# Unread extra columns and wide products of ones on TensorE in a patch encoder with delta attention and a 4-bit feed-forward

### Which function is being tuned?

```python
def reference(x, ...):
    h = tokenizer(x)             # 14x14 patch convolution, local attention in windows of 9, class token
    h = h + attn(layernorm(h))   # 2 layers of delta attention and a gated feed-forward, over 5 slots
    return h + ffn(layernorm(h)) # both operands rounded to 4 bits in blocks of 16, then matmul

def delta_attn(x, Wq, Wk, Wv, Wb, Wo, onorm_w):
    q = l2norm(silu(x @ Wq)); k = l2norm(silu(x @ Wk)); v = silu(x @ Wv)
    beta = sigmoid(x @ Wb) * 2.0
    def step(S, inps):
        pred = einsum('bhkv,bhk->bhv', S, ki)
        S = S + bi[..., None, None] * ki[..., :, None] * (vi - pred)[..., None, :]
        return S, einsum('bhkv,bhk->bhv', S, qi)
    o = rmsnorm(scan(step, 0, (q, k, v, beta)), onorm_w)
    return o @ Wo
```

### Which lines change?

Products with 1, 4 or 8 columns get 64 (`WIDE`) where they write 128 rows; only the old columns are read. `ug` moves to the place of a weight that is no longer needed, so that 64 columns can be read from it. The sums of squares of the keys then lie 16 columns apart, and VectorE reads them at that stride. Products of ones are added in the V part (512 columns), after the outputs (256 columns) and in the last stage (512 columns); one in the front goes from 192 to 512 columns; and of seven in the last stage, two move ahead of the last transposes of weights. On ScalarE `causal(8, 12)` goes ahead of `y_out(1, 0)`.

```diff
+WIDE = 64
...
-        ug = sb("ug", [P, CH, H])
...
-        heads = blk.rearrange("p (h d) -> p h d", h=HP)[:, :, 0]
+        heads = blk.rearrange("p (h d) -> p h d", h=HP)[:, :, 0:WIDE // HP]
...
+        ug = wt[:, T_GQ:T_GQ + 512].rearrange("p (c n) -> p c n", c=CH)
...
+                causal(8, 12)
                 y_out(1, 0)
...
-                causal(8, 12)
                 y_out(1, 1)
...
-                v.tensor_scalar(nsse, ps[:, 0, 0:NG], EPS_RMS, -1.0, ALU.add, ALU.mult).then_inc(S["ss"], 1)
+                sums = ps[:, 0, 0:PJ * WIDE].rearrange("p (g d) -> p g d", g=NG)[:, :, 0]
+                v.tensor_scalar(nsse, sums, EPS_RMS, -1.0, ALU.add, ALU.mult).then_inc(S["ss"], 1)
...
-                    last = mm(ps[:, 7, at:at + 1], sq[:, 0, t * P:(t + 1) * P], ones[:, 0:1], start=True, stop=True)
+                    last = mm(ps[:, 7, at:at + WIDE], sq[:, 0, t * P:(t + 1) * P], ones[:, 0:WIDE], start=True, stop=True)
...
-                    mm(ps[:, b, at:at + n], stat[:, c, P * hf:P * hf + P], moving(c), start=(c == 0), stop=(c == CH - 1))
+                    mm(ps[:, b, at:at + WIDE], stat[:, c, P * hf:P * hf + P], moving(c, WIDE), start=(c == 0),
+                       stop=(c == CH - 1))
...
             project(1)
-            keep_clock(0, 1, 192)
+            keep_clock(0, 1, 512)
             group_scores(1)
...
-                            last = mm(ps[:, 5, H * p:H * p + H], hT[:, c, P * p:P * p + P], wb[:, c, :],
+                            at = L_B + H * c
+                            last = mm(ps[:, 5, H * p:H * p + WIDE], hT[:, c, P * p:P * p + P], wl[:, at:at + WIDE],
...
-                        mm(ps[:, 0, HP * pj:HP * pj + HP], kqsq[:, 0, pj % 2, P * p:P * p + P], heads, start=True, stop=True)
+                        mm(ps[:, 0, WIDE * pj:WIDE * (pj + 1)], kqsq[:, 0, pj % 2, P * p:P * p + P], heads, start=True,
+                           stop=True)
...
-                        last = mm(ps[64 * a:64 * a + 64, 0, 4 * HP:5 * HP], kqsq[:, 0, a, NW:NT], heads, start=True, stop=True)
+                        last = mm(ps[64 * a:64 * a + 64, 0, 4 * WIDE:5 * WIDE], kqsq[:, 0, a, NW:NT], heads, start=True,
+                                  stop=True)
...
                 last.then_inc(S["v_mm"], 1)
+                keep_clock(5, 1, 512)
                 for c in range(CH):
                     last = mm(ps[:, 7, 0:C], hT[:, c, 0:P], wvb[:, c, :, 0:P], start=(c == 0), stop=(c == CH - 1))
...
                 outputs(1).then_inc(S["o_mm"], 2)
+                keep_clock(5, 1, 256)
...
-                    last = mm(ps[0:n, p, 0:1], sqx[:, c, P * p:P * p + n], ones[:, 0:1], start=(c == 0), stop=(c == CH - 1))
+                    last = mm(ps[0:n, p, 0:WIDE], sqx[:, c, P * p:P * p + n], ones[:, 0:WIDE], start=(c == 0),
+                              stop=(c == CH - 1))
...
-            weights_across(6, 9)
-            keep_clock(5, 7)
+            weights_across(6, 8)
+            keep_clock(5, 2)
+            weights_across(8, 9)
+            keep_clock(5, 5)
...
                 last.then_inc(S["out_mm"], 1)
+                if p == 0:
+                    keep_clock(4, 1, 512)
```

More of the change, by code:

```diff
@@ L881, in class_keys @@
                 dve.wait_ge(S["u"], 1)
-                v.tensor_tensor(ug[:, :, :], u[:, :, :],
+                v.tensor_tensor(ug[:, :, 0:H], u[:, :, :],
                                 vec[:, V_GKG:V_GKG + 2].unsqueeze(2).broadcast_to([P, CH, H]), ALU.mult
@@ L1371, in both_windows @@
                     for c in range(CH):
-                        last = mm(ps[64 * a:64 * a + 64, b, at + n:at + 2 * n], stat[:, c, cols], moving(c),
+                        last = mm(ps[64 * a:64 * a + 64, b, at + n:at + 2 * n], stat[:, c, cols], moving(c, n),
                                   start=(c == 0), stop=(c == CH - 1))
@@ L1380, in group_scores @@
                 pe.wait_ge(S["k_free"], 10)
-                both_windows(5, 2 * H * hf, H, lc[:, 1], lambda c: ug[:, c, :], hf).then_inc(S["gsc_mm"], 1)
+                both_windows(5, 2 * H * hf, H, lc[:, 1], lambda c, n: ug[:, c, 0:n], hf).then_inc(S["gsc_mm"], 1)
             def group_stats(hf):
@@ L1388, in group_stats @@
                     pe.wait_ge(S["rk"], 4)
-                both_windows(7, 100 + 2 * hf, 1, sql, lambda c: ones[:, 0:1], hf).then_inc(S["gst_mm"], 1)
+                both_windows(7, 100 + 2 * hf, 1, sql, lambda c, n: ones[:, 0:n], hf).then_inc(S["gst_mm"], 1)
             def group_values(hf):
```

### What does the profiler show before the change?

How to read it: one execution, slowest core, us unless ns; L and a number is a source line. 1 busy time by engine, 2 the same in 40 slices (tenths; PEclk the granted TensorE clock), 3 DMA queues, 4 the chain that set the end, 5 groups by cost and what they waited for, 6 DMA issues and landing times.

```text
span 295.0 us, 9910 instructions
## 1 busy us (share of the span) xinstructions
PE 270.0 (92%) x4473; PEld 207.3 (70%) x4473; DVE 206.8 (70%) x413; ACT 93.9 (32%) x235; POOL 37.9 (13%) x35
## 2 busy tenths in 40 slices
PE   7999999999999899968979999987889999799865
PEld 7666678778997788858857766867866666665443
DVE  3649869987689666457678579465667665497992
ACT  1122301330000136646224431755324243351210
POOL 1991100202992000000000000000000000000000
PEclk9999999999999999989978999977985999889999
DMA  7999900000000000000002105200000000000001
GB/s 280 420 425 418 437 20 0 0 0 2 0 0 2 1 0 3 2 4 0 2 4 64 82 1 184 118 4 2 1 4 2 0 2 0 1 0 2 0 0 44
DMA packets 2730, 18.71 MB, mean 63 GB/s; under 512 B 464, under 2 KB 784, under 8 KB 1936
## 3 DMA queue, kind: packets, MB, share of 16 engines
q1 hardware_dynamic: 2704, 18.34, 15.6%
HBM read 18.01 MB, written 0.33 MB: 62 GB/s over the span
## 4 chain that ended last, share of the span: by engine, by line
PE 76%; DVE 17%; issue 3%; ACT 2%; DMA 1%; DVEq 0%
PE ps L1265 12%; PE ps L1587 8%; PE ps L1309 5%; PE ps L1799 4%; PE ps L1323 4%; PE ps L1688 3%; PE ps L1568 3%; PE ps L1697 3%; PE ps L1423 3%; PE ps L1255 2%; DVE big L1112 2%; PE ps L1841 2%; PE ps L1765 2%; PE ps L1719 2%; DVE wt L1109 2%
## 5 line engine op out<-in xcount | busy, mean ns | idle before, releaser
L1265 PE MATMUL ps<-big,cwb 128*128 128x384 f32 x112 | 37.9, 489 | 0.0
L1265 PEld LDWEIGHTS ps<-big,cwb 128*128 128x128 f32 x112 | 20.9, 190 | 13.0 <-DVE cwb L716 0.3
L1587 PE MATMUL ps<-xT,wl 128*128 128x320 f32 x88 | 24.5, 434 | 0.7 <-ACT wguT L369 0.5
L289 POOL TENSOR_TENSOR xs<-xs,big 128x640 f32<-128x640 f32 x14 | 23.3, 1665 | 1.4
L1587 PEld LDWEIGHTS ps<-xT,wl 128*128 128x128 f32 x88 | 16.6, 190 | 7.8 <-ACT wguT L369 0.7
L1688 PE MATMUL ps<-wt,big 32*32 32x32 f32 x1280 | 15.0, 202 | 4.3 <-DVE big L1112 2.3
L345 ACT COPY pecT<-ps 128x384 f32<-128x384 f32 x12 | 5.7, 478 | 41.0 <-PE ps L1265 41.0
L1688 PEld LDWEIGHTS ps<-wt,big 32*32 32x32 f32 x1280 | 13.4, 113 | 6.4 <-DVE big L1112 3.8
L1109 DVE COPY_PREDICATED wt<-cst,ps 128x320 f32<-128x320 int32 x16 | 8.0, 499 | 13.3 <-PE ps L1697 13.3
L1323 PE MATMUL ps<-wt,pecT 128*128 128x256 f32 x72 | 16.5, 380 | 0.6 <-DVE big L821 0.6
L1309 PE MATMUL ps<-wt,pecT 128*128 128x256 f32 x72 | 16.9, 381 | 0.0
(11 more groups left out here) (306 smaller groups left out, 537.6 us busy)
## 6 DMA issues: line engine op xcount, KB each, us to landing
big<-in_patches SPq DMA_DIRECT2D x6, 960.0 KB, 11.9
wl<-in_layers SPq DMA_DIRECT2D x2, 2176.0 KB, 19.6
wf<-in_ffn SPq DMA_DIRECT2D x1, 2112.0 KB, 17.9
wl<-in_layers SPq DMA_DIRECT2D x2, 1040.0 KB, 15.9
wt<-in_tok SPq DMA_DIRECT2D x1, 1536.0 KB, 24.7
wt<-in_tok SPq DMA_DIRECT2D x1, 768.0 KB, 8.7
cwb<-in_conv SPq DMA_DIRECT2D x1, 640.0 KB, 4.0
cst<-in_constants SPq DMA_DIRECT2D x1, 320.0 KB, 25.1
```

Source lines behind the costliest of these rows:

```text
L289: nc.gpsimd.tensor_tensor(xs[:, hf], old, new, ALU.add).then_inc(S["xsum"], 1)
L1265: last = mm(ps[:, i % 4, 0:GRP], cwc[:, k, c * P:(c + 1) * P], xg[:, g, k, :], start=(k == 0), stop=(k == KC - 1))
L1587: last = mm(ps[:, bank, 0:NT], w(c, j), x[:, c, :], start=(c == 0), stop=(c == CH - 1))
```

### How fast was the old version?

| | before |
|---|---|
| median of 3 runs | 294.82 us |
| profiled execution | 296.84 us, span 295.0 us |
| mean granted clock of TensorE | 0.948 |
| TensorE matmul busy | 270.0 us (92%) |
| VectorE busy | 206.8 us (70%) |
| chain that ended last | PE 76%, DVE 17%, issue 3%, ACT 2% |

### Did it help?

The edit cost 1.9% of the run time.

| | before | after |
|---|---|---|
| median of 10 runs | 294.91 us | 301.15 us |
| ratio of the times | | 1.0186, 95% interval 1.0142 to 1.0229 |
| profiled execution | 296.84 us, span 295.0 us | 301.35 us, span 299.5 us |
| mean granted clock | 0.948 | 0.954 |
| TensorE matmul busy | 270.0 us | 274.2 us |

The kernel is about 6 us slower; the interval leaves open only whether that is a little less or a little more than 2%. The medians are of all runs, while each ratio compares only those runs that lie within 1.5% of the fastest of their kernel. The profiled execution before was 1.9 us above its median and the one after close to its own, so the two traces differ by 4.5 us of the 6.2. For the same reason the row of mean clocks misleads: the trace before has more low clock than is usual (0.948), and later runs of the same kernel that took between 295 and 296 us had 0.952 to 0.959.

What follows compares the result with a forecast made beforehand. It took the kernel, where the change acts, as bound by the chain of waits through TensorE, in places by VectorE, with gains only from the clock. Sum: 294.8 - 1.5 - 0.5 + 0.6 = 293.4 us, range 289.8 to 296.8.

Steps and rivals of the forecast that it cites:

- Extra columns are nearly free: Small products across the kernel: they go at the pace of weight loads, 106 ns per one-column record, so added columns cost almost nothing.
- The wider columns hold the clock in the second layer's V part: Second layer's V part: wider products before it hold the clock; first two V products go from 2.08 to about 1.1 us.
- The product of ones in the V part comes out at zero, as the chain there runs through VectorE: V part: faster V products make room for the 512-column product (0.85 us), and VectorE carries the chain, so net zero.
- The outputs give 1.5 us and lose 0.6: Both layers' outputs: a third of 4.5 us gained, 1.5 us; the 256-column product outlasts its wait, costing 0.6 us.
- Moving two products of ones in the last stage gives 0.5 us: Last stage: two of the seven products of ones move into a wait, saving about 0.5 us.
- The strongest way to slower, 297.2 us, through a low clock in the V part: Second layer's V part: clock stays low, product of ones takes 1.7 us, first level starts 1.6 us later; about 297.2 us.

### Why was the prediction wrong?

It said 293.4 us with a range up to 296.8; the kernel takes 301.15 us. The step that failed is the one that put the new 512-column product of ones in the V part, between the V products, at zero. The main cause of the loss is a pause in the second layer's level loop. The change adds three products of ones ahead of it, 12 instructions with their weight loads. Instructions reach TensorE in packets of 256 (16 KB), and the 12 moved a border between packets from behind the loop's last instruction to two records ahead of its end. The first round then waits for one packet more, 1.92 us, and has 1.88 us more in all. With three tiny products taken away in an earlier wait and everything else of the change kept, the pause went and the kernel took 296.91 us, 4.2 us less; with three tiny products put into the kernel before, the pause came (2.17 us) and it ran 0.9% slower. The second cause is in the last stage, where two stretches at the low clock moved onto dense products and cost 3.15 us in the trace; with that stage as before the kernel took 297.64 us, 3.5 us less. The two differences add to more than the loss of 6.2 us, so neither is the price of its cause alone. With both the V products and the new last stage taken out the kernel took 294.78 us, no more than before.

Point by point:

- *Extra columns are nearly free.* Held: the 18 statistics records went from 1.90 to 1.96 us, and up to the second product group of the first layer's level loop the whole change costs 0.33 us.
- *The wider columns hold the clock in the second layer's V part.* The clock was as forecast, the first four V records taking 1.13 us at 1.00, for 2.08 at 0.50. That the wider columns did it is not shown, and the forecast may have been lucky: with three tiny products put into the kernel before, whose columns are narrow, the same records also took 1.13 us.
- *The product of ones in the V part comes out at zero, as the chain there runs through VectorE.* This is the step that failed. The sum looked at the semaphores only: the level's inputs came from VectorE, so a product in the wait was free. But the loop right behind it stood under `issue`, time for which the profile shows no wait, 0.81 us in the first layer's first round and 1.50 in the second's before, and this pause was passed over. It is a wait for code, which depends on how many instructions stand ahead of it and on when TensorE gets to them. Without the V products the round took 3.13 us for 6.39 and the kernel 295.06 us, 6.1 us less. That moves the border out of the loop as well. The rest may be the later start of the first product group (196.33 us for 195.38), which leaves the next packet less time to come; this fits the traces, but was not tested alone.
- *The outputs give 1.5 us and lose 0.6.* The net was to be 0.9; the two traces show 0.48 and 0.94 us less, 1.4 in all, and the low stretch ended sooner. But the five other traces with the same outputs gained 0.5 to 1.5 us, so the size is not settled. The 0.6 is also a slip: 0.85 us in a wait of 0.45 leaves 0.4 twice, 0.8 us, which would make the sum 293.6. The 256-column product took 1.15 us at the low clock.
- *Moving two products of ones in the last stage gives 0.5 us.* The dense products did begin 0.47 us sooner against what stood before them. What failed is that the clock was not followed further. At full clock the products of ones end 1.63 us ahead of the wait's end, and the first 16 dense records took 6.69 for 5.00 us. With three more products of ones in the wait they took 5.00 us again. Of three traces with the wait unfilled, two had this stretch and all three one in the later dense product; of five with it filled or with the old last stage, none had either. So the unfilled wait goes with the low stretch, but does not bring it each time. The new 512-column product in this stage had no term in the sum; it ran inside a wait, of which 0.89 us were left for 1.74.
- *The strongest way to slower, 297.2 us, through a low clock in the V part.* The sign was right, the mechanism not: the V part had full clock, and the time was 4 us above even this.

The Trainium skill, "Runtime: NRT & Kernel Launch", section "Instruction fetch mechanics", states that code comes in 16 KiB blocks of 256 instructions by the sequencer's own DMA queue, and that crossing a border is mostly hidden. The block agrees with the 256 instructions between the two pauses; "mostly hidden" does not hold in this loop, where borders cost up to 2.26 us each. The measurement decides.

The Trainium skill, "TensorE: Matmul & The Clock Gate", section "What's actually happening", states that the gate looks at how busy the engine has been in windows that run free of the kernel. The traces agree: runs of the changed kernel ended with mean clocks from 0.954 to 0.965, the fast one at 297.93 us for 301.5, and the same dense product was slow in one kernel and not in the next that differed elsewhere.

### What carries over to other kernels?

Time under `issue` at a loop's first round is a price: count the instructions between two such pauses, and where a border stands near the loop's end, a handful of instructions more or less ahead of it can be worth microseconds. Judge a product of ones by which later work meets the low clock, not by the mean granted clock: with everything of the change but its last stage, runs at 297.2 to 297.8 us had 0.964 to 0.971, while the kernel before had 0.958 at 295.5 us. And where a filler keeps the clock up it also ends sooner, so the wait behind it grows; size it at full clock. Last, one trace of a kernel whose low stretches move from run to run is not enough to credit a change with having moved one.

### What did the runs show of the hardware?

- A packet of instructions took 2.2 to 2.9 us from its move on the queue to TensorE's next record in the second layer's loop, and only the loop's first round paused. The later rounds ran through; in six of the eight traces no packet moved on the queue during them, in the two others one did.
- In the four traces with two pauses, TensorE went on behind the second border 3.45 to 4.00 us after it had gone on behind the first (3.73 us in the changed kernel: 1.80 of products, 1.92 of pause). So the pause is what the packet takes less the work that the 256 instructions before it hold; by this sum no pause is to be expected where they take longer, though no run varied that work.
- Six matmul records moved the border by exactly six records, and in the second layer's loop the pause stood at the same record in every trace with the same count, whatever the clock and the time. Its length varied (0.28 to 1.25 us for the one behind record 30). In the first layer's loop one trace shows no pause (160 z records in 1.91 us), where another kernel with the same code up to there paused 0.85 us.
- Three products of 64 columns (0.45 us at full clock) changed the kernel's time by 4.2 us when taken out at one place and by about 2.5 us when put in at another.
